# Reordering the front of a fused cross-attention and expert FFN kernel: split input load, second DMA queue, longer warming, values made earlier

## The edit

- x is loaded as two transfers, each with a semaphore of its own. The query and key weights, the constants and the value weights are issued from ScalarE's queue instead of SyncE's.
- ScalarE spreads the weights in four pieces instead of two: group 0 of keys, group 0 of queries, then groups 1 to 3 of each.
- VectorE finishes statistics and normalisation of tile 0 before it looks at tile 1; tile 1 is normalised behind the first `pack`, and the copy of its transpose comes behind the third.
- `make_values` runs before the fourth `pack` instead of behind the first unit's maxima.
- TensorE runs 21 warming matmuls instead of 14, and projects `PROJ[2]` before it transposes tile 1 instead of after it.

```diff
--- before.py
+++ after.py
@@ -38,7 +38,7 @@
 
 PROJ = [(1, 0), (1, 1), (0, 0), (0, 1), (1, 2), (0, 2), (1, 3), (0, 3)]
 DIRECT = 2
-FRONT_WARM, EARLY_WARM, TAIL_WARM = 14, 2, 8
+FRONT_WARM, EARLY_WARM, TAIL_WARM = 21, 2, 8
 
 
 C_ID, C_LO, C_HEAD, C_GE, C_GT, C_N = 0, P, P + 2, P + 6, P + 22, P + 38
@@ -144,6 +144,7 @@
         gate_bank, up_bank, down_bank, mix_bank = [bank[0], bank[1]], [bank[2], bank[3], bank[6]], [bank[4], bank[5]], misc
 
 
+        s_x1_in = sem("x_second_tile_loaded")
         s_x, s_cst, s_wqkv, s_wv, s_ctx = (sem("x_loaded"), sem("cst_loaded"), sem("wq_wk_loaded"),
                                             sem("wv_loaded"), sem("ctx_loaded"))
         s_wo_in, s_mask, s_mask1 = sem("wo_loaded"), sem("mask_loaded"), sem("mask1_loaded")
@@ -206,13 +207,12 @@
 
         @block.sync
         def _(sp):
-            sp.dma_start(x0[:, :, :], x.rearrange("(t p) c -> p t c", p=P)).then_inc(s_x, 16)
-            sp.dma_start(w4[:, 0:2, :], wts[:, 0:2, :]).then_inc(s_wqkv, 16)
+            x_tile = x.rearrange("(t p) c -> p t c", p=P)
+            sp.dma_start(x0[:, 0, :], x_tile[:, 0, :]).then_inc(s_x, 16)
             sp.dma_start(ctx_sb[:, :], ctxT).then_inc(s_ctx, 16)
-            sp.dma_start(cst[:, :], consts).then_inc(s_cst, 16)
             by_tile = mask.rearrange("(t p) k -> p t k", p=P)
+            sp.dma_start(x0[:, 1, :], x_tile[:, 1, :]).then_inc(s_x1_in, 16)
             sp.dma_start(mask_sb[:, 0, :], by_tile[:, 0, :]).then_inc(s_mask, 16)
-            sp.dma_start(w4[:, 2:3, :], wts[:, 2:3, :]).then_inc(s_wv, 16)
             sp.dma_start(mask_sb[:, 1, :], by_tile[:, 1, :]).then_inc(s_mask1, 16)
             sp.dma_start(bv_sb[:, :], bv.partition_broadcast(P)).then_inc(s_bv, 16)
             sp.dma_start(bo_sb[:, :], bo.partition_broadcast(P)).then_inc(s_bo, 16)
@@ -279,6 +279,7 @@
 
 
             pool.wait_ge(s_x, 16)
+            pool.wait_ge(s_x1_in, 16)
             pool.wait_ge(s_bo, 16)
             pool.tensor_tensor(xb[:, :, :], x0[:, :, :], bo_sb[:, :].unsqueeze(1).to_broadcast([P, QT, P]),
                                ALU.add).then_inc(s_xb, 1)
@@ -311,13 +312,17 @@
 
         @block.scalar
         def _(act):
+            act.dma_start(w4[:, 0:2, :], wts[:, 0:2, :]).then_inc(s_wqkv, 16)
+            act.dma_start(cst[:, :], consts).then_inc(s_cst, 16)
+            act.dma_start(w4[:, 2:3, :], wts[:, 2:3, :]).then_inc(s_wv, 16)
             act.wait_ge(s_pset, 2)
             act.activation(preload[:, 0:1], one[:, :], ACT.Exp)
 
             act.wait_ge(s_wqkv, 16)
-            for n in (1, 0):
-                act.activation(wqk[:, n, :, :, :], w4[:, n, :].rearrange("p (g c) -> p g c", g=G).unsqueeze(2)
-                               .to_broadcast([P, G, 4, 32]), ACT.Copy).then_inc(s_wqk, 1)
+            for g0, g1 in ((0, 1), (1, G)):
+                for n in (1, 0):
+                    act.activation(wqk[:, n, g0:g1, :, :], w4[:, n, 32 * g0:32 * g1].rearrange("p (g c) -> p g c", c=32)
+                                   .unsqueeze(2).to_broadcast([P, g1 - g0, 4, 32]), ACT.Copy).then_inc(s_wqk, 1)
             act.wait_ge(s_cst, 16)
 
             def low_rows(n, g):
@@ -494,22 +499,24 @@
             dve.wait_ge(s_x, 16)
             spread_of(0, loaded_x, stat, s_stat)
             aggregate(0, stat, mv, s_stat)
+            add_epsilon(0, mv, s_stat, s_var)
+            normalise(0, xn, loaded_x, mv, rstd, s_rstd, s_xn)
+            dve.wait_ge(s_x1_in, 16)
             spread_of(1, loaded_x, stat, s_stat)
-            add_epsilon(0, mv, s_stat, s_var)
             aggregate(1, stat, mv, s_stat)
             add_epsilon(1, mv, s_stat, s_var)
-            for t in range(QT):
-                normalise(t, xn, loaded_x, mv, rstd, s_rstd, s_xn)
             dve.wait_ge(s_cst, 16)
             copy_xnT(0)
             pack(*PROJ[0])
-            copy_xnT(1)
+            normalise(1, xn, loaded_x, mv, rstd, s_rstd, s_xn)
             for n, g in PROJ[1:3]:
                 pack(n, g)
+            copy_xnT(1)
 
             dve.wait_ge(s_pack, packed(0, 0))
             for j in range(0, HG, 2):
                 by_head(dve, 0, j, j + 2, 0).then_inc(s_qhd, 1)
+            make_values()
             pack(*PROJ[3])
 
             def tops(u):
@@ -570,8 +577,6 @@
 
             for u in range(UNITS):
                 tops(u)
-                if u == 0:
-                    make_values()
                 if u < 2:
                     for n, g in PROJ[4 + 2 * u:6 + 2 * u]:
                         pack(n, g)
@@ -741,17 +746,18 @@
             project(*PROJ[0])
             pe.wait_ge(s_cst, 16)
             transpose_xn(0)
+            pe.wait_ge(s_wqk, 3)
             project(*PROJ[1])
             pe.wait_ge(s_xnT, 1)
+            project(*PROJ[2])
             transpose_xn(1)
-            pe.wait_ge(s_wqk, 2)
-            project(*PROJ[2])
             pe.wait_ge(s_wv, 16)
             for kt in range(QT):
                 ins = pe.matmul(v_bank[:, kt * P:(kt + 1) * P], ctx_sb[:, kt * P:(kt + 1) * P], w4[:, 2, :],
                                 start=True, stop=True)
             ins.then_inc(s_v, 1)
             pe.wait_ge(s_xnT, 2)
+            pe.wait_ge(s_wqk, 4)
             project(*PROJ[3])
 
             pe.wait_ge(s_pack, packed(1, 0))
```

## What the kernel has to compute

```python
xn = layernorm(x)
q, k, v = xn @ wq.T + bq, ctx @ wk.T + bk, ctx @ wv.T + bv
p = softmax(where(mask == 0, -inf, q @ k.T / sqrt(8)))      # per head
x = x + (p @ v) @ wo.T + bo
xn2 = layernorm(x)
w = top-2 softmax of (xn2 @ router_w), spread over 4 experts
x = x + sum_e w[e] * ((silu(xn2 @ gate_w[e] + gate_b[e]) * (xn2 @ up_w[e] + up_b[e])) @ down_w[e] + down_b[e])
```

## Baseline

| what | value |
|---|---|
| median of 3 runs | 137.57 us (136.87 to 137.97) |
| the profiled execution's own time | 137.57 us |
| its span, slowest core (all cores) | 135.8 us (133.0 to 135.8) |
| busy share of the span: TensorE / ScalarE / VectorE / GpSimd | 94% / 84% / 75% / 73% |
| chain that ended last: TensorE / VectorE / DMA / ScalarE / GpSimd | 86% / 5% / 3% / 2% / 1% |
| VectorE operations of the front, one each: copy of transposed xn; normalise; `pack` (256 wide); `by_head`, both halves; values | 0.29; 0.35; 0.48; 0.76; 0.42 us |
| ScalarE operations of the front: spread copies of query and key weights, both; `low_rows` | 1.15; 0.56 us |
| TensorE busy from 5 to 6, 6 to 12, 14 to 16, 18 to 30 us | 0.35; 6.0; 0.83; 11.82 us |
| granted TensorE clock, mean of the slowest core | 0.996 |

### Its profile

How to read it: one execution, slowest core, us unless ns; L and a number is a source line. 1 busy time by engine, 2 the same in 40 slices (tenths; PEclk the granted TensorE clock), 3 DMA queues, 4 the chain that set the end, 5 groups by cost and what they waited for, 6 DMA issues and landing times.

```text
span 135.8 us, 3210 instructions; the slowest of 8 cores (133.0 to 135.8 us)
## 1 busy us (share of the span) xinstructions
PE 127.2 (94%) x1095; PEld 119.3 (88%) x1095; DVE 101.7 (75%) x285; ACT 114.1 (84%) x250; POOL 99.4 (73%) x74
## 2 busy tenths in 40 slices
PE   7599689999979999999999999999999999999990
PEld 5288468777769999999999999999999999999980
DVE  0476999997536898899767469888786786966782
ACT  4345999995559999989999699999999999999550
POOL 3335399996306999997998598999988899898100
PEclk9999999999999999999999999999999999999998
DMA  5639940044300677776439986666686677200001
GB/s 71 173 55 277 316 171 5 4 127 121 103 0 5 168 179 214 183 187 215 120 99 187 251 310 223 157 207 211 198 252 150 206 186 186 81 0 0 5 0 39
DMA packets 8800, 19.14 MB, mean 141 GB/s; under 512 B 1224, under 2 KB 3024, under 8 KB 8784
## 3 DMA queue, kind: packets, MB, share of 16 engines
q1 hardware_dynamic: 8784, 18.94, 50.2%
HBM read 18.80 MB, written 0.14 MB: 139 GB/s over the span
## 4 chain that ended last, share of the span: by engine, by line
PE 86%; DVE 5%; DMA 3%; ACT 2%; POOL 1%; issue 1%; SPq 0%; DVEq 0%
PE bank L905 16%; PE bank L908 15%; PE bank L906 15%; PE bank L932 7%; PE bank L925 7%; PE bank L926 7%; PE bank L786 5%; PE bank L802 3%; PE bank L724 3%; PE bank L774 3%; DMA w<-in_wts 3%; DVE bank L525 2%; DVE qkpack L470 1%; POOL qhead L202 1%; PE bank L751 1%
## 5 line engine op out<-in xcount | busy, mean ns | idle before, releaser
L290 POOL TENSOR_TENSOR wlo<-wraw,whi 128x768 fp32r<-128x768 f32 (+1 forms) x44 | 80.7, 1838 | 13.2 <-ACT whi L425 11.8
L674 DVE SCALAR_TENSOR_TENSOR bank<-bank,wbias,gact 128x256 f32<-128x256 f32 x84 | 37.3, 488 | 20.5 <-ACT gact L403 20.5
L905 PE MATMUL bank<-xhi,whi 128*128 128x256 f32 x172 | 49.1, 285 | 0.4 <-ACT xhi L368 0.4
L906 PE MATMUL bank<-xhi,wlo 128*128 128x256 f32 x172 | 48.4, 281 | 0.0
L908 PE MATMUL bank<-xlo,whi 128*128 128x256 f32 x172 | 48.4, 281 | 0.0
L403 ACT ACTIVATE gact<-bank,wbias 128x256 f32<-128x256 f32 x88 | 37.3, 485 | 4.2 <-PE bank L908 3.0
L425 ACT ACTIVATE whi<-wraw 128x768 fp32r<-128x768 f32 (+1 forms) x41 | 35.3, 860 | 1.3 <-DMA wraw<-in_wpair 1.2
L905 PEld LDWEIGHTS bank<-xhi,whi 128*128 128x128 f32 x172 | 32.5, 189 | 0.7 <-ACT xhi L368 0.6
L906 PEld LDWEIGHTS bank<-xhi,wlo 128*128 128x128 f32 x172 | 32.4, 188 | 0.0
L908 PEld LDWEIGHTS bank<-xlo,whi 128*128 128x128 f32 x172 | 32.4, 188 | 0.0
L691 DVE TENSOR_TENSOR hlo<-bank,hhi 128x512 fp32r<-128x512 f32 x40 | 27.3, 683 | 0.2
(11 more groups left out here) (122 smaller groups left out, 140.4 us busy)
## 6 DMA issues: line engine op xcount, KB each, us to landing
wraw<-in_wpair SPq DMA_DIRECT2D x40, 384.0 KB, 4.0
wraw<-in_wlast SPq DMA_DIRECT2D x4, 320.0 KB, 3.7
mixb<-shares SPq DMA_DIRECT2D x1, 512.0 KB, 6.1
mask_sb<-in_mask SPq DMA_DIRECT2D x2, 128.0 KB, 3.8
x<-in_x SPq DMA_DIRECT2D x1, 128.0 KB, 2.3
w<-in_wts SPq DMA_DIRECT2D x1, 128.0 KB, 3.7
ctx_sb<-in_ctxT SPq DMA_DIRECT2D x1, 128.0 KB, 3.5
w<-in_wts SPq DMA_DIRECT2D x2, 64.0 KB, 5.6
```

The source lines that it names most:

```text
L290: pool.tensor_tensor(lo[:, 0:w], raw[:, 0:w], hi[:, 0:w].bitcast(F32), ALU.subtract).then_inc(s_w, 1)
L674: ins = dve.scalar_tensor_tensor(out=dst, in0=src, scalar=bias, in1=gate, op0=ALU.add, op1=ALU.mult)
L905: pe.matmul(dst, hi, xhi[:, :], start=True, stop=False)
L906: pe.matmul(dst, lo, xhi[:, :], start=False, stop=False)
```

## On the chip

The edit saved 0.72% of the run time.

The changed kernel takes 0.9928 of the time before (95% interval 0.9902 to 0.9954), which is 1.0 us of 137.8. Its median over 20 runs is 137.22 us beside 137.81 us, but these medians hold executions that the ratio leaves out as slow, one of the kernel before (150.87 us) and eight of the changed kernel (138.2 to 139.2 us, each long by one or two cores and for no known reason), and with the eight counted the mean of the changed kernel is only 0.2 us lower (137.55 against 137.78). The forecast was 135.7 us (range 134.9 to 137.1), a ratio of 0.986; the ratio gives a little more than half of the forecast gain, and the median lies just above the range. The profiled execution took 136.65 us, with spans of 133.6 to 134.8 us (before: 133.0 to 135.8). So in these two executions the slowest core gained 1.0 us, and the fastest lost 0.6.

What follows compares the result with a forecast made beforehand. The front was taken as bound by the weights' landing and half-pace TensorE, then by VectorE. Maxima 1.8 us earlier plus 0.3 from the values, less some waits, gave 1.9: 137.6 - 1.9 = 135.7 us, range 134.9 to 137.1.

Steps and rivals of the forecast that it cites:

- The clock step: Front projections on TensorE: the rise from 1.2 to 2.4 GHz comes near the first projection instead of at 12 us.
- that the loads would be ready: Front: weights, issued first on a second queue, are spread by about 5.4 us; first projection about 0.3 us earlier, without gap.
- that VectorE binds the stretch to the maxima: Front after the first projection ends at 5.85: VectorE's work sets the maxima at 10.2 instead of 12.02, gaining 1.8 us.
- the forecast's sum: First projection's end to maxima: rounding, four packs, normalisation, copy, head spreads and values total 4.3 us.
- The step on the values: Values leave the run of maxima and packs before the GpSimd spread at 17.09, returning 0.3 us more.
- The step that the gain passes through to the end: Behind 18 us TensorE is busy nearly throughout, so the 1.9 us gain reaches the end: 135.7 us.
- the 0.2 us that the forecast held back for waits: Whole front: gains of 1.8 and 0.3 us, less some waits, were taken as 1.9 us.

## Review

### Why the forecast had the direction right and the size twice too large

**Main cause of the measured gain: seven more warming matmuls.** With nothing but 21 instead of 14 of them the kernel took 0.9895 of the time before (0.985 to 0.9939); with everything else of the change but still 14 it took 1.0058 (1.0014 to 1.0102). Those seven took the latest start of the FFN from 38.5 to 37.0 us, by ending the slow pace of TensorE in the front. The reordering, the second queue and the early values, taken together, gain nothing without the warming.

**The clock step held on six cores of eight from the first projection, on the other two a little later.** The forecast read from durations that TensorE's projections ran at half pace in the front of the slowest core, and expected them at the fast one from near the start. Measured: that core was one of the two that began at the slow pace again; its first projection record went from 1.22 us to 1.06 and its third from 0.64 to 0.49, and its first maxima came 1.4 us earlier. The third in the kernel before:

```profile
7.94 0.64 PE L724 MATMUL bank<-xnT,wqk 128*128 128x128 f32 x2
```

Across the cores of the kernel before the fast pace came anywhere between the first projection, at 5.3 us, and 12 us, on the same instruction stream; one core was fast at 5.4 us and slow again from about 7.2 to 10.5, and there the granted clock reads 0.50 from 8 to 10 us. Fourteen warming matmuls end at 4.05 us and leave TensorE idle until 5.0 to 6.2, and the FFN starts between 35.8 and 38.5 us; in the changed kernel the warming lasts until 5.0 to 5.5 and the first projection follows at 4.8 to 5.5, its record overlapping the last of them. The length of the gap alone doesn't order the cores before: one with a gap of 2.0 us was fast, one with 1.0 slow. The Trainium skill, "TensorE: Matmul & The Clock Gate", Part 1, says that the mechanism behind the rise runs free and isn't restarted by a kernel, so that the point of the rise varies, and gives about ±500 ns for it. The trace agrees that it varies, but by 6.7 us between two cores of one execution, and the measurement decides; no run here shows the cause.

**Failed step: that the loads would be ready.** The forecast set the first pack of VectorE at 6.4 us, right behind the first projection and its rounding, and never costed the landing of x. Measured: the first pack starts at 7.57 us on the core whose FFN starts last, 1.17 later, and the maxima at 11.17 instead of 10.2. VectorE, in order, copies and packs nothing before it has made the statistics of x tile 1, and these start at 5.57 to 6.74 us, where they started at 3.35 to 3.64 before. Six of the eight cores start the FFN 30.6 us behind that moment. It came late for three reasons. Tile 1 is third on its queue, behind the context, and lands at 5.5 to 6.7 us; with it put second it landed at 3.5 to 4.3. The weights now run beside x: with x in one transfer, first on its queue as in the kernel before, but with the weights still on ScalarE's queue, x reached VectorE at 4.0 to 4.4 us on all cores instead of 2.9 to 3.2, so the second queue alone costs it 1.1 us. And the new order on VectorE puts tile 0's normalisation between the two statistics: they start 1.63 us apart instead of 0.43 even where both tiles have landed. On the core whose FFN starts last VectorE waits 2.09 us for tile 1; on three others it waits at most 0.09, and the late tile 0 and the order set the time.

**A second step came out by luck: that VectorE binds the stretch to the maxima.** From the first pack to the maxima the latest core needs 3.60 us, against 3.74 in the forecast's sum. But the sum holds 0.42 us for the values, and they cost nothing there: with the values moved back behind the maxima, these start just as long (4.43 us) behind the statistics of tile 1. The fourth pack waits for ScalarE's rounding of the fourth projection, for 0.39 us with the values early and 0.72 with them late, and that wait stands where the forecast had work.

**How the loads push each other.** The Trainium skill, "DMA: Bandwidth & Descriptors", section "Issuing engines are not separate DMA queues", says that transfers started by different engines run on the same 16 DMA engines and interleave. The runs agree as far as they go: the 1.1 us of x above are such a price, and with tile 1 put ahead of the context the statistics of tile 1 start at 4.6 to 5.5 us, but the context landed at 5.3 to 7.7 us instead of 3.8 to 5.4, TensorE waited up to 2.92 us for it, and the kernel took 1.0078 of the time before.

**The step on the values was right in size, with a condition the forecast didn't see.** It gave 0.3 us for making the values ahead of the attention units; with the values put back, the FFN starts 30.93 us behind the statistics of tile 1 instead of 30.60, so it is 0.33. But at the new place they need the value bias at about 9.5 us. In the changed kernel it lands at 7.5 to 9.4, just in time (one core waits 0.45 us). With the loads as in the kernel before it lands at 7.8 to 11.4: VectorE waited up to 2.22 us, on two cores the granted clock then fell to 0.50, and the kernel took 1.001 of the time before; with only the values moved back, 0.9948 (0.9921 to 0.9976). So the early values gain only where the bias lands in time. An earlier issue alone doesn't see to that: the bias is issued at 3.03 us in the changed kernel and at 4.07 with the old loads, but with x in one transfer it was issued at 2.65 and landed at 7.6 to 11.5, and VectorE waited for it on seven cores, up to 2.37 us. What decides its landing wasn't tested.

**The step that the gain passes through to the end was nearly right.** Behind the start of the FFN the kernel before takes 97.2 to 97.3 us on every core, the changed one up to 97.7: on two cores ScalarE's and then GpSimd's split of one step wait for weights that SyncE issues behind the store and reload of the routing shares. This is the changed kernel's list of waits on its slowest core, 66 to 82 us (who waited for whom: us, times, longest):

```profile
POOL wlo L291 <- ACT whi L430: 3.2, 4, 2.2
ACT whi L430 <- DMA wraw<-in_wpair: 1.8, 1, 1.8
PEld bank L911 <- POOL wlo L291: 0.5, 1, 0.5
PE bank L911 <- POOL wlo L291: 0.3, 1, 0.3
```

It cost the slowest span 0.1 us: without it that core would end at about 134.3, and the next one stands at 134.7. In the run with the old loads and late values TensorE of one core waited 1.9 us in the same way. With 21 warming matmuls as the only change one core waited 0.6, so neither the reordering nor the second queue is needed for it. Why it strikes some cores and not others wasn't tested.

**The bookkeeping, for the profiled execution of each kernel.** Forecast: 1.9 us. Late start of VectorE's work on the slowest core: the maxima at 11.17 instead of 10.2, less the 0.2 us that the forecast held back for waits, is 0.8. Wait in the FFN: 0.1. Left: 1.0 us, as between the two slowest spans (135.8 and 134.8). It closes so well partly by luck: the executions of the changed kernel that the ratio uses differ among themselves by 1.2 us (136.1 to 137.4).

**What stays open.** Warming alone and the whole change have overlapping intervals (0.985 to 0.9939 and 0.9902 to 0.9954) and were not measured side by side, so these ratios don't show that the rest of the change makes the kernel slower. Two things say that it does. The mean start of the FFN is 36.35 us against 36.89, in one profiled execution of each. And the changed kernel with its values moved back was measured beside the warming alone, with medians of 136.50 and 135.75 us and no overlap (136.12 us and more against 136.11 and less); of these 0.75 us the late values explain 0.33. How much is the order on VectorE and how much the loads is bounded only roughly: with the old loads, late values and the new order the mean start is 36.67. Open too is why eight of twenty executions of the changed kernel took 138.2 us or more, with one or two cores 2 to 3.5 us longer than the middle of the others; none of them was profiled.

### What to carry to other kernels

A front whose time differs by 2.7 us between cores that run the same program has a cause to look for before anything is reordered; here one constant took most of it away (0.9 us are left with 21 warming matmuls). Before a load is put on a second queue, write down when each load lands and which in-order engine stands at its semaphore: here the load that gained pushed another back, and an operation that was moved forward had to wait for the landing of its operands. The metric is the slowest core, so read the same milestone on all cores, and forecast its latest value after the change, not that of the core which was slowest before.

### What the runs showed of the hardware that was not expected

- The granted clock reads 1.00 from 5 to 12 us on core 4 of the kernel before, while its projections run at half pace (the row below, 8 to 9 us: busy us of PE, PEld, DVE, ACT and POOL, then a clock of 1.00); in other stretches the record does show it, as 0.50 with matmuls of 1.19 and 1.06 us (8 to 9 us in the run with tile 1 ahead of the context). A granted clock of 1.0 in the front didn't prove the fast pace; the durations did.

```profile
8.00:9.00 1.00, 1.00 (x6) 1.00 (x6) 0.77 (x3) 0.92 (x2) 0.10 (x1) 1.00 0.24 47
```

- Once fast, TensorE could lose the pace by waiting. In the run with tile 1 ahead of the context it was busy to 4.9 us and idle to 7.85, and the clock read 0.77 and then 0.50. With the old loads and early values it was busy on one core for 1.2 us of the four from 12 to 16, and the clock read 0.50 from 16 on. It didn't always lose it: on another core of that run it was busy for 1.0 us of the three from 12 to 15, and the clock stayed at 1.00.
- A transfer of 128 KB at the head of its queue reached its reader at 2.8 to 3.6 us on the 32 cores of the four kernels in which the other loads followed on the same queue (2.9 to 3.2 in the kernel before), and at 4.0 to 4.4 when 128 KB of weights were issued at the same moment from another.
